# Two attentions of a hybrid block: one common order of TensorE's work and PSUM banks, biases in a 97th weight row, two quads' contexts packed, the own tile as a scaled sum

### What is the reference?

```python
x = x + conv_scan_block(group_norm(x))          # 4 images, 16 x 16 pixels, 192 channels
t = to_tokens(x)                                # 256 tokens of 192
t = t + causal_attention(layer_norm(t))         # the first attention, 12 heads of 16
def ffn_block(x):                               # x = layer_norm(t)
    h = layer_norm(x) * ln1_g + ln1_b
    q, k, v = split(h @ in_w.T + in_b)
    attn = softmax(q k^T / 4)                   # the second attention, not causal
    x = x + (attn v) @ out_w.T + out_b
    x = x + gelu(x @ w1 + b1) @ w2 + b2
    xm = layer_norm(x) * ln2_g + ln2_b
    return x + sum over the top 2 of 4 experts of gate * expert(xm)
t = t + ffn_block(layer_norm(t))
# causal attention: softmax over keys <= query of (q k^T / 4), times v, @ W_proj + b_proj;
# q, k, v = split(layer_norm(t) @ W_attn + b_attn)
```

### What does the change do?

Both attentions now follow one order of work, with other PSUM banks for projections, scores, turned maxima, values and contexts. The input features have a 97th row of ones in their own buffers, and the weights a 97th row with the biases in the second half. ScalarE copies queries, the middle quad's keys and the values; VectorE copies the other two quads' keys. The contexts of quads 0 and 1 are put beside each other in the 32 places of a head and turned back by one transpose; quad 2 has one of its own, and the output weights have two blocks of 128 rows in place of three. The own tile comes from the transposed features as a sum of two tiles, each scaled by its factor and the norm's gain, in place of matmuls with scaled identities. The runs of `keep_busy` before the output projections are shorter. Lines that are only removed from the lists of calls are cut below, as the listing above has them.

```diff
-        hT = xg
-        hT_own = conv[:, :].rearrange("p (c l) -> p c l", c=2)
-        cT = sp_three[:, 2, :].rearrange("p (q l) -> p q l", q=QUADS)
+        hT = sb("hT", [HALF + 1, 2, TOKENS])
+        hT_own = sb("hT_own", [HALF + 1, 2, TILE])
+        own_part = sb("own_part", [HALF, 2, TILE])
+        own_g = sb("own_g", [128, TILES, 2])
...
+        MAX_SLOT = ((0, 1), (3, 0), (0, 1))
+        EXP_SLOT = ((1, 2), (2, 3), (1, 2))
+        TURN_BANK = (2, 6, 1)
+        CONTEXT_BANK = (1, 0, 6)
+        PROJ_BANK = (7, 0)
+        def qk_bank(l, g, part):
+            return banks[:, ((4, 5), (6, 7), (4, 7))[g][part], 0:TILE if l == 1 and part == 0 else TOKENS]
+        def turned(l, g):
+            return banks[:, TURN_BANK[g], 0:queries_of(l)]
+        def context_bank(g, tile):
+            return banks[:, CONTEXT_BANK[g], TILE * tile:TILE * (tile + 1)]
...
+        v_psum = by_tiles(banks[:, 0, :])
...
-                for slot in range(3):
+                for slot in range(2):
...
-                    if l == 1:
-                        pe.wait_ge(own_done, 1)
-                        for c in range(2):
-                            for tl in range(TILES):
-                                mm = nc.tensor.matmul(banks[0:HALF, 4 + c, 0:TILE], h_tok[:, tl, HALF * c:HALF * (c + 1)],
-                                                      own_ident[:, tl, :], start=(tl == 0), stop=(tl == TILES - 1))
-                        mm.then_inc(own_turned, 1)
...
+                    def with_ones(c):
+                        return slice(0, HALF + c)
+                    def project(g, part):
                         at = 128 * (2 * g + part)
...
                         tokens = hT_own if l == 1 and part == 0 else hT
...
+                        halves(qk_bank(l, g, part), lambda c: w_qkv[l][with_ones(c), c, at:at + 128],
+                               lambda c: tokens[with_ones(c), c, :]).then_inc(qk_done[l], 1)
...
+                                mm = nc.tensor.matmul(context_bank(g, tile)[SLOT * j:SLOT * (j + 1), :],
                                                       v_aug[:, kt, QUAD * g + j, :], probs[g][:, j, at:at + TILE],
                                                       start=(n == 0), stop=(n == len(blocks_of_tile) - 1),
                                                       tile_position=(0, SLOT * j), skip_group_check=True)
+                        return mm
+                    def quad_context(g):
+                        for tile in range(queries // TILE):
+                            if g == QUADS - 1:
+                                pe.wait_ge(p_done[l], 2 * g + tile + 1)
+                            mm = context(g, tile)
                         mm.then_inc(av_done[l], 1)
...
+                    def project_context(n, tl):
+                        return nc.tensor.matmul(banks[:, PROJ_BANK[tl], 0:WIDTH],
...
                     if causal:
                         keep_busy(12, banks[:, 5, JOB:JOB + TILE])
...
+                    pe.wait_ge(ones_set, 1)
+                    pe.wait_ge(hT_done[l], 2)
+                    project(0, 1)
+                    if l == 1:
                         pe.wait_ge(own_T_done, 2)
...
+                    project(0, 0)
+                    project(1, 0)
+                    pe.wait_ge(k_copied[l], 1)
+                    pe.wait_ge(qk_copied[l], 1)
+                    max_scores(0)
+                    project(1, 1)
+                    project(2, 0)
+                    pe.wait_ge(qk_copied[l], 3)
+                    hide_pair_if(3, maskq)
+                    pe.wait_ge(top_done[l], 1)
+                    hide_pair_if(0, maskq)
+                    turn_maxima(0)
+                    hide_if(3, maskk)
+                    max_scores(1)
+                    pe.wait_ge(qk_copied[l], 4)
+                    hide_pair_if(2, maskk)
+                    pe.wait_ge(q_shifted[l], 1)
+                    hide_if(2, maskk)
+                    exp_scores(0)
+                    pe.wait_ge(top_done[l], 3)
+                    project(2, 1)
+                    pe.wait_ge(p_done[l], 1)
+                    hide_pair_if(1, maskq)
+                    pe.wait_ge(top_done[l], 4)
+                    hide_pair_if(0, maskq)
+                    turn_maxima(1)
+                    pe.wait_ge(k_copied[l], 2)
+                    max_scores(2)
+                    hide_if(7, maskk)
+                    pe.wait_ge(p_done[l], 2)
+                    hide_pair_if(2, maskk)
+                    pe.wait_ge(q_shifted[l], 2)
+                    hide_if(6, maskk)
+                    exp_scores(1)
+                    pe.wait_ge(top_done[l], 5)
+                    values(0)
+                    turn_maxima(2)
+                    hide_pair_if(1, maskk)
+                    values(1)
+                    pe.wait_ge(p_done[l], 3)
+                    hide_pair_if(2, maskk)
+                    pe.wait_ge(q_shifted[l], 3)
+                    exp_scores(2)
+                    pe.wait_ge(v_copied[l], 1)
+                    quad_context(0)
+                    pe.wait_ge(p_done[l], 4)
+                    quad_context(1)
+                    quad_context(2)
+                    pe.wait_ge(loads[f"w_o{l}"], 16)
+                    keep_busy(4, banks[:, 4, 0:TILE])
+                    pe.wait_ge(ctx_done[l], 1)
+                    for tl in range(queries // TILE):
+                        project_context(0, tl)
+                    keep_busy(8, banks[:, 4, 0:TILE])
+                    pe.wait_ge(ctx_done[l], 2)
+                    for tl in range(queries // TILE):
+                        project_context(1, tl).then_inc(proj_done[l], 1)
+                    keep_busy((54, 8)[l], banks[:, 4, 0:TILE])
                 attention(0)
...
+                        nc.vector.tensor_scalar(hT[0:HALF, 0, :], h_psum(0), h_g[0:HALF, 0:1], h_b[0:HALF, 0:1],
+                                                ALU.mult, ALU.add).then_inc(hT_done[l], 1)
+                        dve.wait_ge(own_done, 1)
+                        link(nc.vector.tensor_scalar(own_part[:, 0, :], h_psum(0)[:, 0:TILE], own_g[0:HALF, 0, 0:1],
+                                                     h_b[0:HALF, 0:1], ALU.mult, ALU.add))
+                        for c in range(2):
+                            if c == 1:
+                                dve.wait_ge(own_part_done, 1)
+                            nc.vector.scalar_tensor_tensor(out=hT_own[0:HALF, c, :], in0=h_psum(c)[:, TILE:TOKENS],
+                                                           scalar=own_g[0:HALF, 1, c:c + 1], in1=own_part[:, c, :],
+                                                           op0=ALU.mult, op1=ALU.add).then_inc(own_T_done, 1)
+                    def copy_keys(g, nth):
+                        dve.wait_ge(qk_done[l], nth)
+                        nc.vector.tensor_copy(kT[:, g, :], qk_bank(l, g, 1)).then_inc(k_copied[l], 1)
+                    copy_keys(0, 1)
                     def maxima(g, pair):
...
+                    n = queries // SLOT
+                    by_slots = lambda buf: buf[:, 0:queries].rearrange("p (b r) -> p b r", r=SLOT)
+                    def normed_context(g):
+                        dve.wait_ge(av_done[l], g + 1)
+                        out = by_slots(ctx_last)[:, :, 0:HEAD] if g == 2 else \
+                            by_slots(ctx_n)[:, :, HEAD * g:HEAD * (g + 1)]
+                        link(nc.vector.transpose(ctx_t[:, 0:queries], banks[:, CONTEXT_BANK[g], 0:queries]))
+                        link(nc.vector.reciprocal(inv_sum[:, 0:n], ctx_t[:, SUM_ROW:queries:SLOT]))
+                        link(nc.vector.tensor_tensor(out, by_slots(ctx_t)[:, :, 0:HEAD],
+                                                     inv_sum[:, 0:n].unsqueeze(2).to_broadcast([128, n, HEAD]),
                                                      ALU.mult))
...
+                    def turn_back(part, src):
+                        nc.vector.transpose(cT[:, part, 0:queries], src[:, 0:queries]).then_inc(ctx_done[l], 1)
                     maxima(0, 0)
                     maxima(0, 1)
                     shift(0)
                     maxima(1, 0)
                     maxima(1, 1)
+                    copy_keys(2, 6)
+                    shift(1)
                     maxima(2, 0)
...
                     maxima(2, 1)
                     shift(2)
...
+                    normed_context(0)
+                    normed_context(1)
+                    turn_back(0, ctx_n)
                     if l == 0:
...
+                        dve.wait_ge(last_set, 1)
+                    normed_context(2)
+                    turn_back(1, ctx_last)
...
+                        sc.wait_ge(own_done, 1)
+                        nc.scalar.activation(own_part[:, 1, :], h_psum(1)[:, 0:TILE], ACT.Identity,
+                                             scale=own_g[0:HALF, 0, 1:2], bias=h_b[0:HALF, 1:2]).then_inc(own_part_done, 1)
```

(105 more changed lines are left out.)

165 lines of the change are left out of this document (25 added, 140 removed).

### What did one profiled run look like?

How to read it: one execution, slowest core, us unless ns; L and a number is a source line. 1 busy time by engine, 2 the same in 40 slices (tenths; PEclk the granted TensorE clock), 3 DMA queues, 4 the chain that set the end, 5 groups by cost and what they waited for, 6 DMA issues and landing times.

```text
span 151.8 us, 3614 instructions; the slowest of 8 cores (150.5 to 151.8 us)
## 1 busy us (share of the span) xinstructions
PE 136.0 (90%) x1527; PEld 116.3 (77%) x1527; DVE 92.8 (61%) x202; ACT 59.1 (39%) x136; POOL 55.1 (36%) x61
## 2 busy tenths in 40 slices
PE   7787999798888877989999999799999899999993
PEld 7666689766666655678887888698777798999992
DVE  3565699999999999944616575864655504040211
ACT  3029757665444445501042435005248040353240
POOL 0350906666777777731240000037400101119300
DMA  6799999998940000000000000000000000000000
GB/s 123 190 263 238 233 278 232 210 253 261 417 174 0 0 0 4 0 0 4 0 0 4 0 4 2 4 0 0 4 0 4 0 0 4 0 0 6 0 0 26
DMA packets 2122, 11.16 MB, mean 74 GB/s; under 512 B 365, under 2 KB 846, under 8 KB 1882
## 3 DMA queue, kind: packets, MB, share of 16 engines
q1 hardware_dynamic: 2106, 10.93, 27.7%
HBM read 10.84 MB, written 0.10 MB: 72 GB/s over the span
## 4 chain that ended last, share of the span: by engine, by line
PE 47%; DVE 8%; issue 2%; POOL 1%; ACT 0%; DVEq 0%
PE banks L447 17%; PE banks L857 6%; PE banks L442 6%; PE banks L678 6%; PE banks L716 2%; PE banks L708 2%; DVE states L1038 2%; PE banks L622 1%; PE banks L699 1%; POOL norm_rstd L1411 1%; PE banks L641 1%; DVE sp_three L1134 1%; DVE y_s L1131 1%; DVE y_s L1129 1%; PE banks L594 1%
## 5 line engine op out<-in xcount | busy, mean ns | idle before, releaser
L1454 POOL TENSOR_TENSOR states<-states,C_rows 128x1024 f32<-128x1024 f32 x11 | 26.2, 2384 | 11.7 <-DVE states L1038 10.2
L442 PE MATMUL banks<-warm 128*128 128x128 bf16 x420 | 28.4, 226 | 1.3 <-DVE warm L905 1.0
L442 PEld LDWEIGHTS banks<-warm 128*128 128x128 bf16 x420 | 26.2, 102 | 3.4 <-issue 1.0
L1038 DVE TENSOR_TENSOR_SCAN states<-sp_three,banks 128x512 f32<-128x512 f32 x24 | 27.9, 1204 | 0.3 <-ACT sp_three L1314 0.3
L525 PEld LDWEIGHTS banks<-parts,slot_store 128*128 128x128 f32 x192 | 23.8, 190 | 5.3 <-issue 5.2
L525 PE MATMUL banks<-parts,slot_store 128*128 128x256 f32 x192 | 26.4, 289 | 1.0 <-ACT sp_three L1314 0.8
L1314 ACT ACTIVATE sp_three<-banks,a_neg 128x255 f32<-128x255 f32 x48 | 18.8, 473 | 17.0 <-PE banks L525 17.0
L1411 POOL TENSOR_TENSOR norm_rstd<-norm_var,half 128x2 f32<-128x2 f32 (+1 forms) x5 | 3.6, 720 | 37.3 <-DVE norm_var L901 37.3
L1102 DVE TENSOR_REDUCE slot_store<-banks 128x2 fp32r<-128x512 f32 (+1 forms) x18 | 9.9, 597 | 10.7 <-PE banks L678 10.7
L1031 DVE TENSOR_TENSOR banks<-banks,B_rows 128x512 f32<-128x512 f32 x24 | 15.3, 684 | 0.0
L447 PE MATMUL banks<-fT,w_up 96*128 96x128 f32 x120 | 14.5, 277 | 0.0
(11 more groups left out here) (194 smaller groups left out, 189.4 us busy)
## 6 DMA issues: line engine op xcount, KB each, us to landing
w_up<-w_up_dram SPq DMA_DIRECT2D x1, 2880.0 KB, 30.0
w_dn<-w_dn_dram SPq DMA_DIRECT2D x1, 2880.0 KB, 36.1
w_qkv<-w_qkv_dram SPq DMA_DIRECT2D x2, 720.0 KB, 15.7
rows_of<-rows_of_dram SPq DMA_DIRECT2D x1, 770.0 KB, 11.0
w_o<-w_o_dram SPq DMA_DIRECT2D x2, 288.0 KB, 16.3
consts<-consts_dram SPq DMA_DIRECT2D x1, 474.0 KB, 7.6
second<-second_dram SPq DMA_DIRECT2D x1, 459.0 KB, 5.1
b_ex<-b_ex_dram SPq DMA_DIRECT2D x1, 384.0 KB, 36.7
```

Of the source, the lines that this page charges most:

```text
L442: nc.tensor.matmul(where, warm[:, :], warm[:, :], start=True, stop=True, skip_group_check=True)
L1038: nc.vector.tensor_tensor_scan(state[g % HELD][:, order], decays[g % 2][:, order], now[:, order], 0.0, ALU.mult, ALU.add).then_inc(scan_do ...
L1454: nc.gpsimd.tensor_tensor(now[:, :], now[:, :], C_rows[:, :], ALU.mult).then_inc(cmul_done, 1)
```

### How fast was the old version?

| | |
|---|---|
| median of 3 runs | 154.48 us (153.86 to 154.63) |
| the profiled execution | 153.57 us |
| its span, slowest core | 151.8 us (cores 150.5 to 151.8) |
| TensorE busy | 136.0 us (90%) |
| VectorE busy | 92.8 us (61%) |
| ScalarE busy | 59.1 us (39%) |
| GpSimd busy | 55.1 us (36%) |
| granted TensorE clock, by core | 0.999 to 1.0 |

### What was predicted before the run?

TensorE was taken to bound the first attention up to the contexts, VectorE the tail behind them. Gains of 1.1 us there and 0.8 us in the second attention, 1.9 us off 154.48 us, gave 152.6 us, range 151.6 to 153.7 us.

### Did it help?

Faster: a run takes 0.78% less time than it did.

Over 10 runs the changed kernel takes 152.65 us (151.9 to 155.18) and the kernel before 153.8 us (153.59 to 154.63). The ratio is 0.9922, with a 95% interval of 0.9892 to 0.9951: about 1.2 us faster. The profiled execution took 152.38 us.

A forecast was written before the change was run, and what follows sets the result against it.

The forecast's parts named there:

- The first attention up to the contexts: First projection to contexts, where TensorE alone sets the pace: all matmuls stay and no wait stands out, so no gain.
- The tail of the first attention: Behind the first attention's contexts: VectorE runs 11 operations for 16 and ends 1.3 us sooner; about 1.1 us reaches the end.
- The second attention: Whole second attention: copies on two engines, value copy on ScalarE and one projection matmul fewer give together about 0.8 us.
- The last part: Behind the second attention's last transpose: one projection matmul left of two, half of 0.92 us, so 0.4 us gained.
- Keys and queries copied on two engines side by side: Start of the second attention: these copies give back the own tile's later end; gain 0 to 0.2 us.
- Its sum: Own tile in the second attention: three VectorE operations replace matmuls; the two-operand ones end about 0.6 us after the old copy.
- The value copy: Second attention, between values and contexts: VectorE's 0.56 us bias addition becomes a ScalarE copy beside the last scores, 0.2 to 0.4 us.
- the strongest risk: Second attention: VectorE's added operations delay maxima TensorE waits for, 0.45 us at four places, 1.8 us; 154.9 us; slower 0.04.

### Why the direction was right and the sum too large

**The outcome and its main cause.** The change made the kernel about 1.2 us faster (ratio 0.9922). The main cause is the packing of the contexts: two quads share one transpose back, the last quad is not halved, and the output projection has two weight blocks for three. With it alone, put into the kernel before, the kernel took 152.29 us against 153.91 us (ratio 0.9889), and the stretch from the scan's last norm to the first feed-forward matmul fell from 51.97 to 50.50 us. With the whole change it is 51.05 us: the rest of the change costs 0.55 us there and gives nothing net. In the time of the whole kernel that rest is not clear of the noise (0.9871 to 0.9908 for the packing alone, 0.9892 to 0.9951 for the whole change).

**The forecast total.** The forecast was a gain of 1.9 us and a time of 152.6 us, and 152.65 us was measured. That the time agrees so closely is luck: the kernel before was taken at 154.48 us from 3 runs, and stands at 153.8 us over 10, and these 0.7 us too much offset a gain that was forecast 0.7 us too large. The gain was 1.2 us.

**The first attention up to the contexts: no gain.** Right. TensorE has work without a break there, and from first projection to first context it took 15.94 us before and 15.91 us after. Another order of the same work can't shorten a stretch in which one engine is never without work.

**The tail of the first attention: forecast 1.3 us on VectorE, 1.1 us at the end.** Counting instructions was right: 16 became 11, and 5.3 us became 3.92 us. The part that reaches the end was right too as a price of the packing: alone it brought the add 1.03 us closer to the first context transpose (5.70 to 4.67 us). The difference to VectorE's 1.38 us is lost in the last projection. Of the old kernel's two halves of the last quad the first was projected from 98.27 us on, beside VectorE's last transpose, and the add came 0.40 us behind that transpose; undivided, both tiles wait for one transpose, and it comes 0.75 us behind. In the changed kernel only 0.66 us arrived. VectorE let 0.43 us pass between a wait that had been met (97.55 us) and its add (97.98 us), where it was 0.07 us in the kernel with only the packing. Four tiny memsets near the start of VectorE's program took 0.37 us off the stretch, with data, banks and semaphores unchanged; the kernel as a whole did not get faster by them (152.67 us). So the loss comes from where the add falls in VectorE's instruction stream: the add is the 188th row of VectorE in the trace, waits included, and all seven kernels with packed contexts fit one late place at that row. What makes it late stays open. The forecast had no such term.

**The second attention: forecast 0.8 us, measured 0.3 us.** The total failed in two of its terms, and a third came from another cause.
- The last part, forecast at 0.4 us for one projection matmul fewer, gave 0.43 us from first context to add (4.80 to 4.37 us), and the packing alone gives the same. Only 0.32 us of it lies behind the last transpose (1.01 to 0.69 us). The other 0.11 us is VectorE's: its tail has 11 operations for 8, but takes 2.97 us from the first to the last, for 3.08.
- Keys and queries copied on two engines side by side were forecast at 0 to 0.2 us. The first scores came 0.28 us sooner, but the traces don't give that to the copies: VectorE's copy of the keys ends at 104.34 us and ScalarE's of the queries begins at 104.39 us, one behind the other as before. What went is a wait of TensorE. The old kernel's projections took two banks in turn, so the third, into the bank of the keys, waited 0.31 us for ScalarE's copy of them, and the eight matmuls of queries took 1.44 us. In the changed kernel the third has a bank of its own, and they take 1.08 us. This is read from the traces and programs, and wasn't tried by itself. The own tile has no part in it: made by matmuls again, the scores came 4.01 us behind the norm, against 4.04 us. Its sum was forecast to end 0.6 us later than the old copies and ended 0.3 us later (2.8 us behind the norm for 2.5), while TensorE was still projecting the keys.
- The value copy was forecast at 0.2 to 0.4 us for leaving VectorE. That was the first failed term. In the old timeline the value add ran from 114.66 to 115.22 us and the scores beside it, started at 114.46 us for 0.73 us, ended at 115.19 us. The contexts began at 115.28 us; about 0.1 us was to be had.
- The second failed term was one that I named as the strongest risk but left out of the sum: TensorE's fixed order waits for VectorE. From first scores to first context the second attention took 9.23 us before and 9.64 us after. TensorE is idle for 1.2 us there, where it was for 0.2 us, and 0.41 us of this 1.0 us shows in the length. The three long waits are 0.27, 0.46 and 0.44 us, until maxima are read, keys copied and maxima read again. In the last of these waits the old kernel projected the values: they went to bank 3, which the maxima of the last quad do not use. In the common order they go to bank 0, which those maxima are still reading, so they come behind them. The first wait is of the same kind: the last keys go to bank 7, where maxima of the middle quad are still being read, and VectorE's copy of these keys, for which the second wait stands, comes later with it. That the banks make these waits is read from the two traces and programs; it wasn't tried by itself. The sooner scores and the waits together cost 0.13 us (0.41 less 0.28).

**What is left.** Of the 0.55 us that the rest of the change costs, 0.37 us is the late add and 0.13 us the second attention; the remaining 0.07 us or so lies ahead of the first projection, and nothing was tried on it. The measured 1.2 us is some 0.25 us more than the 0.92 us of the attentions' stretch. The part before it took 68.4 us in the profiled execution of the kernel before, 68.1 us in that of the changed kernel, and 68.5 to 69.1 us in the six variants tried (means over the cores); why it varies stays open. Splitting the slow 97-row weight transfers (27 to 29 GB/s from 20 to 40 us) into 96 rows and one, so that their traffic was back above 230 GB/s, left the attentions' stretch at 51.04 us and the mean span 1.08 us under the kernel before, so the transfers were not shown to help or to hurt.

### What carries over to other kernels?

Where one engine's chain of small dependent operations ends a stage, count them: packing two results into one layout, and not halving the last one, took 5 of 16 away and was worth more than the rest of a large rewrite. But the count isn't the price: in the second attention 11 operations took less time than 8, and undividing the last part gave back 0.35 us in the projection behind it. An order of work that suits a stage with a busy TensorE need not suit the same stage with half the queries. There the waits surface, and the traces point to which bank the next work may use: one more bank for projections went with 0.28 us gained, and values in a bank that was still being read with a wait of 0.44 us. Before an operation is priced for moving to another engine, look at what runs beside it and ends with it.

### What did the runs show of the hardware?

- VectorE was late by about 0.37 us at one place in its instruction stream, the 188th row of its trace in the seven kernels with packed contexts. It showed in full only in those where the engine had just finished a wait and had nothing queued (0.43 us from the wait to the add, in place of 0.07 us); with four instructions more the late place fell behind a running transpose and cost nothing. That this is the fetching of instructions is only an inference: in the trace (core 2) a block of 8 KB on the instruction queue starts at 98.66 us in the changed kernel, 5.72 us behind the first context transpose, and at 96.58 us, 3.25 us behind it, with the four memsets added; in both VectorE is at its 189th or 190th row then. The Trainium skill, page "Runtime: NRT & Kernel Launch", section "Instruction fetch mechanics", says that crossing an instruction block costs one update of a DMA tail, mostly hidden. By that rule the lateness would be hidden in the kernel with the memsets and not in the changed one; no run here shows that it is the fetching.
- While the weights with 97 rows are loaded, the profile shows 26 to 32 GB/s in its slices. With the same weights loaded as 96 rows and 1 it shows 239 and 312 GB/s from 20 to 40 us, all loads together. The first big transfer behind them lands 42.6 us after its issue in place of 30.6 us. These are the lines of the changed kernel and of the one with the split load:

```profile
w_up<-w_up_dram SPq DMA_DIRECT2D x1, 2880.0 KB, 42.6
```

```profile
w_up<-w_up_dram SPq DMA_DIRECT2D x1, 2880.0 KB, 30.6
```

  The Trainium skill, page "DMA: Bandwidth & Descriptors", section "Why a DMA increments its semaphore by 16 and not by 1", says that the number of engines is the largest up to 16 that divides the slowest dimension of both sides, and gives 16 for 96 rows. For 97 rows, a prime number, the rule comes out at 1. The traces agree: a DMA share of 0.07 and 0.06 of the 16 engines from 20 to 40 us, near one in sixteen. No cost was shown here (0.1 to 0.2 us isn't excluded); the first use of these weights is at 76.20 us.
